# Softplus as one activation, row sums on TensorE, weights split with a scale from a bound

**Trace summary.** One profiled execution on the slowest core, in us unless ns is written; L12 is line 12 of the kernel. 1 busy time (PEld: TensorE's weight loads), 2 busy tenths in 40 slices (PEclk: granted clock), 3 DMA queues, 4 the chain that ended last, 5 costly groups with the idle time before them and its releaser, 6 DMA issues.

```text
span 179.4 us, 3667 instructions; the slowest of 8 cores (176.4 to 179.4 us)
## 1 busy us (share of the span) xinstructions
PE 168.2 (94%) x1269; PEld 113.7 (63%) x1269; DVE 147.8 (82%) x434; ACT 129.8 (72%) x234; POOL 96.7 (54%) x103
## 2 busy tenths in 40 slices
PE   7999998999879999999999999898997999999993
PEld 7998897855434555445455545554575697697793
DVE  1255999989948799989977799989999999988642
ACT  2315897999445999967785867664869889999740
POOL 1204664555526609779699887384672252725540
PEclk9999999999969999999999999999999999999999
DMA  5899300000302111522154124212020000001013
GB/s 127 163 248 338 145 0 0 5 0 0 62 0 59 29 31 29 92 59 59 34 87 87 30 59 60 38 37 46 0 62 2 0 5 0 0 0 62 7 51 117
DMA packets 20593, 10.01 MB, mean 56 GB/s; under 512 B 17888, under 2 KB 18400, under 8 KB 20576
## 3 DMA queue, kind: packets, MB, share of 16 engines
q1 hardware_dynamic: 20576, 9.78, 23.1%
HBM read 4.54 MB, written 1.05 MB: 31 GB/s over the span
## 4 chain that ended last, share of the span: by engine, by line
PE 59%; DVE 27%; issue 6%; ACT 3%; POOL 3%; DVEq 0%; POOLq 0%
PE ps_T L781 6%; PE ps_R L829 4%; PE ps_R L830 3%; PE ps_R L831 3%; PE ps_Z L829 3%; PE ps_Z L831 3%; PE ps_Z L830 3%; DVE norm_stats L336 3%; DVE rows L529 2%; DVE x L482 2%; PE ps_Q L849 2%; DVE state L474 2%; PE ps_H L829 2%; PE ps_Q L850 2%; PE ps_H L830 2%
## 5 line engine op out<-in xcount | busy, mean ns | idle before, releaser
L265 POOL TENSOR_TENSOR norm_rstd<-norm_var,minus_half 128x4 f32<-128x4 f32 (+1 forms) x18 | 17.7, 985 | 36.4 <-DVE norm_var L348 25.3
L291 POOL TENSOR_TENSOR state_lo<-state,state_hi 128x512 f16<-128x512 f32 x20 | 23.4, 1174 | 22.0 <-ACT state_hi L669 11.7
L296 POOL TENSOR_TENSOR kept<-zgate,state 128x512 f32<-128x512 f32 x20 | 25.5, 1273 | 5.5 <-ACT zgate L684 5.2
L620 ACT ACTIVATE rows<-x,norm_shift,norm_rstd 128x128 f32<-128x128 f32 x48 | 19.9, 485 | 5.6 <-POOL norm_shift L268 5.5
L678 ACT ACTIVATE rgate<-ps_R,brz,gscale 128x512 f32<-128x512 f32 x20 | 15.5, 775 | 6.2 <-PE ps_R L831 5.9
L336 DVE BATCH_NORM_STATS2 norm_stats<-x 128x6 f32<-128x128 f32 x64 | 14.1, 280 | 4.2 <-DMA x<-x_in 4.0
L449 DVE TENSOR_TENSOR agg_lo<-ps_Q,agg_hi 128x512 f16<-128x512 f32 x20 | 13.7, 686 | 4.2 <-ACT agg_hi L673 4.1
L684 ACT ACTIVATE zgate<-ps_Z,brz,gscale 128x512 f32<-128x512 f32 x20 | 15.6, 779 | 2.0 <-PE ps_Z L831 1.7
L673 ACT ACTIVATE agg_hi<-ps_Q 128x512 f16<-128x512 f32 x20 | 11.8, 592 | 5.4 <-PE ps_Q L850 5.4
L455 DVE SCALAR_TENSOR_TENSOR rgate<-ps_H,bhn,rgate 128x512 f32<-128x512 f32 x20 | 14.9, 746 | 0.9 <-ACT rgate L678 0.8
L849 PE MATMUL ps_Q<-pattern,node_hi 128*128 128x128 f16 x80 | 11.1, 219 | 2.8 <-issue 2.8
(11 more groups left out here) (304 smaller groups left out, 503.8 us busy)
## 6 DMA issues: line engine op xcount, KB each, us to landing
x<-x_in SPq DMA_DIRECT2D x4, 256.0 KB, 7.4
adjT<-adjT_in SPq DMA_DIRECT2D x4, 256.0 KB, 7.6
adj<-adj_in SPq DMA_DIRECT2D x4, 256.0 KB, 7.6
out<-hid SPq DMA_DIRECT2D x3, 256.0 KB, 2.5
fold_pack<-fold_in SPq DMA_DIRECT2D x1, 512.0 KB, 8.5
late_pack<-late_in SPq DMA_DIRECT2D x1, 448.0 KB, 8.4
node_hi<-state_hi SPq DMA_TRANSPOSE x16, 2.4
node_lo<-state_lo SPq DMA_TRANSPOSE x16, 2.5
```

What stands on the lines that cost most here:

```text
L265: nc.gpsimd.tensor_tensor(at(n.rstd, part), at(n.var, part), at(minus_half, part), ALU.pow)\
L291: nc.gpsimd.tensor_tensor(state_lo[g][:], state[g][:], state_hi[g][:], ALU.subtract).then_inc(state_ready, 1)
L296: nc.gpsimd.tensor_tensor(kept[g][:], zgate[g][:], state[g][:], ALU.mult).then_inc(kept_done, 1)
L620: last = nc.scalar.activation(of(rows, b), of(x, b), ACT.Relu, bias=n.shift[:, b:b + 1], scale=n.rstd[:, b:b + 1])
```

**Old kernel.**

| what | before |
|---|---|
| median of 3 runs | 181.06 us (180.99 to 182.35) |
| the profiled execution | 181.19 us |
| its span on the slowest core | 179.4 us (cores 176.4 to 179.4) |
| TensorE busy (PE) | 168.2 us, 94% |
| VectorE busy (DVE) | 147.8 us, 82% |
| ScalarE busy (ACT) | 129.8 us, 72% |
| GpSimd busy (POOL) | 96.7 us, 54% |
| the chain that ended last | PE 59%, DVE 27%, issue 6%, ACT 3%, POOL 3% |

**Computes.**

```python
h = relu(layernorm(x)); x = x + relu(concat(h, (adj / (rowsum(adj) + 1e-8)) @ h) @ weight + bias)      # L0
h = relu(layernorm(x))                                                                                # L1
for l in range(5):
    agg = (adj != 0).T @ (h @ weight[l])
    r, z = sigmoid(...), sigmoid(...)          # gates: agg @ w_ih.T + h @ w_hh.T + biases
    n = tanh(i_n + r * h_n)
    h = (1 - z) * n + z * h
x = x + h * nodemask
h = relu(layernorm(x)); xn = layernorm(h) * gamma + beta                                              # L2
x = x + softplus(xn @ W_self + (eye - s_out * adj * s_in) @ xn @ W_neigh)   # s: 1/sqrt of the column and row sums
h = relu(layernorm(x)); x = x + relu(((1 + eps) * h + adj @ h) @ W1 + b1) @ W2 + b2                   # L3
```

**Change tried.** Softplus is one activation that reads and writes the bank in PSUM, and one add follows. The row sums of the adjacency are products of its transpose with a column of ones. The scale is taken from a bound, 128 times the largest value of w_ih times the largest of the message weights, or the largest of w_hh if that is more; so it needs only the loaded weights, which are loaded right behind the first x. The folds stay in PSUM until they are split, without a copy. L3's first product is done in pieces of 128 columns. The banks and the order of work on every engine are set anew; the filler products go from 348 to 231. Of the order lists only parts are shown.

```diff
-GATE_TABLE, LOG_TABLE = "sigmoid_and_others", "natural_log_exp_and_others"
+GATE_TABLE, SOFT_TABLE = "sigmoid_and_others", "softplus"
...
-        ps_row, ps_peak = psR[0:1, 0:P], psR[:, P:P + 1]
+        ps_row, ps_peak = psR[0:1, 0:3 * P], psR[:, 3 * P:3 * P + 1]
         bank_of = {use: [bank[n] for n in names] for use, names in BANK_OF.items()}
+        def weights(n):
+            return hhT[:] if n == 0 else bank_of["fold"][n - 1][:, 0:GATES * P]
...
-            load_x(0)
-            load_adjT(0)
-            sp.dma_start(l0_pack[:], c["l0_in"]).then_inc(l0_loaded, 16)
-            load_adj(0)
-            sp.dma_start(fold_pack[:], c["fold_in"]).then_inc(fold_loaded, 16)
-            load_x(1)
-            sp.dma_start(wide[:, LAYERS, :], c["hhT_in"]).then_inc(hh_loaded, 16)
-            sp.dma_start(column_pack[:], c["columns_in"]).then_inc(columns_loaded, 16)
-            load_adjT(1)
-            load_adj(1)
-            load_x(2)
-            load_adjT(2)
-            load_adj(2)
-            load_x(3)
-            load_adjT(3)
-            load_adj(3)
-            sp.dma_start(late_pack[:], c["late_in"]).then_inc(late_loaded, 16)
+            load_x(0); load_fold(); load_hh(); load_columns(); load_l0(); load_adjT(0); load_x(1); load_adj(0); load_adjT(1); load_x(2); load_adj(1); load_adjT(2); load_adj(2); load_x(3); load_adjT(3); load_adj(3); load_late()
             turn_high(2); turn_low(2); turn_high(4); turn_low(4); turn_high(5); turn_low(5); turn_high(7); turn_low(7)
-            turn_high(8); turn_low(8); turn_low(9); turn_high(9); turn_high(10); turn_low(10); turn_high(11); turn_low(11)
-            turn_high(12); turn_low(12); turn_low(13); turn_high(13); turn_high(14); turn_low(14); turn_high(15)
+            turn_low(8); turn_high(8); turn_high(9); turn_low(9); turn_high(10); turn_low(10); turn_high(11); turn_low(11)
...
@@ -365,11 +370,10 @@
                   .then_inc(pattern_done, 1)
             def sum_rows(g):
-                dve.wait_ge(adj_loaded[g], 16)
-                nc.vector.tensor_reduce(at(sums, GROUPS[g]), graphs(across(adj, GROUPS[g])), AX, ALU.add).then_inc(row_summed, 1)
-                here = at(row_inv, GROUPS[g])
-                dve.wait_ge(row_summed, g + 1)
-                nc.vector.tensor_scalar(here, at(sums, GROUPS[g]), ROW_EPS, None, ALU.add).then_inc(row_safe, 1)
+                here, ps = at(row_inv, GROUPS[g]), bank_of["add_rows"][g]
+                dve.wait_ge(rows_added, g + 1)
+                nc.vector.tensor_scalar(here, ps[:, 0:GB], ROW_EPS, None, ALU.add).then_inc(row_safe, 1)
+                nc.vector.tensor_copy(at(sums, GROUPS[g]), ps[:, 0:GB]).then_inc(row_summed, 1)
                 dve.wait_ge(row_safe, g + 1)
                 nc.vector.reciprocal(here, here).then_inc(row_inv_done, 1)
...
-            def extreme_of_fold(l):
-                dve.wait_ge(copied, l + 1)
-                nc.vector.tensor_reduce(ext[:, l:l + 1], wide[:, l, :], AX, ALU.max, apply_absolute_value=True)\
-                  .then_inc(fold_extremes, 1)
+            def extreme_of_fold():
+                dve.wait_ge(fold_loaded, 16)
+                nc.vector.tensor_reduce(ext[:, 0:1], ihT, AX, ALU.max, apply_absolute_value=True)
+                nc.vector.tensor_reduce(ext[:, 1:2], fold_pack[:, GATES * P:], AX, ALU.max, apply_absolute_value=True)\
+                  .then_inc(fold_extreme, 1)
             def extreme_of_hh():
                 dve.wait_ge(hh_loaded, 16)
-                nc.vector.tensor_reduce(ext[:, LAYERS:LAYERS + 1], wide[:, LAYERS, :], AX, ALU.max,
-                                        apply_absolute_value=True).then_inc(hh_extreme, 1)
-            def extreme_of_all():
-                dve.wait_ge(fold_extremes, LAYERS)
-                dve.wait_ge(hh_extreme, 1)
-                nc.vector.tensor_reduce(ext[:, LAYERS + 1:LAYERS + 2], ext[:, 0:LAYERS + 1], AX, ALU.max)\
-                  .then_inc(extreme, 1)
+                nc.vector.tensor_reduce(ext[:, 2:3], hhT[:], AX, ALU.max, apply_absolute_value=True).then_inc(hh_extreme, 1)
             def peak_of_row():
                 dve.wait_ge(row_made, 1)
-                nc.vector.tensor_reduce(peak[:], ps_row, AX, ALU.max).then_inc(peak_made, 1)
+                nc.vector.tensor_reduce(peak[:], ps_row.rearrange("o (t p) -> o t p", p=P), AX, ALU.max).then_inc(row_peaks, 1)
+                dve.wait_ge(row_peaks, 1)
+                nc.vector.scalar_tensor_tensor(bound[:], peak[:, 0:1], float(P), peak[:, 1:2], ALU.mult, ALU.mult)\
+                  .then_inc(fold_bound, 1)
+                dve.wait_ge(fold_bound, 1)
+                nc.vector.tensor_tensor(bound[:], bound[:], peak[:, 2:3], ALU.max).then_inc(peak_made, 1)
             def scales():
                 dve.wait_ge(spread, 1)
                 nc.vector.tensor_scalar(top[:, 2:3].bitcast(I32), ps_peak.bitcast(I32), 0x7F800000,
                                         None, ALU.bitwise_and).then_inc(scale_link, 1)
                 dve.wait_ge(scale_link, 1)
-                nc.vector.tensor_scalar(top[:, 0:1], top[:, 2:3], 2.0 ** -60, None, ALU.max).then_inc(scale_link, 1)
+                nc.vector.tensor_scalar(top[:, 0:1], top[:, 2:3], 2.0 ** -60, 2.0 ** 100, ALU.max, ALU.min).then_inc(scale_link, 1)
                 dve.wait_ge(scale_link, 2)
                 nc.vector.reciprocal(top[:, 3:4], top[:, 0:1]).then_inc(scale_link, 1)
...
@@ -436,8 +441,8 @@
             def split_low(n):
                 l = SPLIT_ORDER[n]
                 dve.wait_ge(w_hi_done, n + 1)
-                nc.vector.scalar_tensor_tensor(w_lo[:, l, :], wide[:, l, :], wscale[:], w_hi[:, l, :],
-                                               ALU.mult, ALU.subtract).then_inc(w_lo_done, 1)
+                nc.vector.scalar_tensor_tensor(w_lo[:, l, :], weights(n), wscale[:], w_hi[:, l, :], ALU.mult, ALU.subtract)\
+                  .then_inc(w_lo_done, 1)
...
@@ -547,17 +552,11 @@
                 nc.vector.tensor_tensor(at(norm2.var, part), at(l2_mv, part)[:, :, 1], at(inner, part), ALU.add)\
                   .then_inc(norm2.var_ready, 1)
-            def add_relu(p):
-                part = PIECES[p]
-                dve.wait_ge(abs_done, p + 1)
-                nc.vector.scalar_tensor_tensor(across(x, part), seats(bank_of["l2_sum"][p], part), 0.0, across(x, part),
-                                               ALU.max, ALU.add).then_inc(relu_added, 1)
             def close2(p):
                 part = PIECES[p]
-                dve.wait_ge(relu_added, p + 1)
-                dve.wait_ge(log_done, p + 1)
-                nc.vector.tensor_tensor(across(x, part), across(x, part), across(soft, part), ALU.add).then_inc(x3_done, 1)
+                dve.wait_ge(soft_done, p + 1)
+                nc.vector.tensor_tensor(across(x, part), seats(bank_of["l2_sum"][p], part), across(x, part), ALU.add)\
+                  .then_inc(x3_done, 1)
             def statistics3(p):
                 dve.wait_ge(x3_done, p + 1)
...
@@ -578,32 +577,31 @@
                 nc.vector.tensor_tensor(across(out, part), seats(bank_of["project"][p], part), across(skip, part), ALU.add)\
                   .then_inc(out_done, 1)
-            constants(); statistics0(0); nonzero(0); sum_rows(0); statistics0(1); extreme_of_fold(0); sum_rows(1)
...
-            candidate(16); statistics_of_rows(0); reset(17); candidate(17); take_new(16); aggregate_low(18); update(16)
-            take_new(17); update(17); leave(1); reset(18); statistics2(1); candidate(18); clip(1); statistics_of_rows(1)
-            add_relu(0); take_new(18); keep_lapT(2); update(18); aggregate_low(19); close2(0); leave(2); statistics3(0)
-            reset(19); keep_lapT(3); candidate(19); statistics2(2); take_new(19); clip(2); update(19); statistics_of_rows(2)
-            leave(3); statistics2(3); add_relu(1); clip(3); statistics_of_rows(3); close2(1); statistics3(1); leave(4)
...
@@ -633,14 +631,13 @@
             def normal3(p):
                 norm(norm3, PIECES, p)
-            def copy_fold(l):
-                act.wait_ge(folded, l + 1)
-                nc.scalar.activation(wide[:, l, :], fold_bank[l][:, 0:GATES * P], ACT.Copy).then_inc(copied, 1)
             def split_high(n):
-                l = SPLIT_ORDER[n]
                 act.wait_ge(scales_ready, 1)
-                nc.scalar.activation(w_hi[:, l, :], wide[:, l, :], ACT.Copy, scale=wscale[:]).then_inc(w_hi_done, 1)
+                if n == 0:
+                    act.wait_ge(hh_loaded, 16)
+                else:
+                    act.wait_ge(folded, n)
+                nc.scalar.activation(w_hi[:, SPLIT_ORDER[n], :], weights(n), ACT.Copy, scale=wscale[:]).then_inc(w_hi_done, 1)
             def l0_rowsT(g):
...
@@ -708,15 +705,12 @@
                 act.wait_ge(l2_neigh_made, p + 1)
                 nc.scalar.activation(across(neigh, part), seats(bank_of["l2_products"][p], part), ACT.Copy).then_inc(l2_neigh_done, 1)
-            def logarithm(p):
```

(128 more changed lines are left out.)

133 lines of the change are left out of this document (55 added, 78 removed).

**Forecast.** VectorE was taken to bound 17 to 30 and 103 to 130 us, TensorE 50.5 to 103 us and after 151 us. Terms: 3.5 + 2.5 - 0.5 = 5.5 us, so 175.5 us, range 171.5 to 179.5.

**After the run.** Change in run time: -3.0%.

The kernel after takes 176.26 us (median of 4 runs), the kernel before 181.38 us in the same session: a ratio of 0.970, with a 95% interval from 0.964 to 0.976, so about 5.4 us less.

What follows compares the result with a forecast made beforehand.

Steps and rivals of the forecast that it cites:

- the opening: 17 to 30 us: fold extremes and row sums leave VectorE's chain, first gates stop waiting for the scale; net 3.5 us gained.
- The step that failed: Softplus in the second half: two VectorE adds of 0.685 us and earlier work save 2 us, the rest 0.5 us after 151 us.
- The middle: TensorE's full stretch, 50.5 to 103 us: the folds moved into it take back about 0.5 us.
- L3's product in 128 columns: L3's product done in 128 columns: claimed to move nothing.
- The rival named: 117 fewer filler products keep TensorE at half clock some 10 us more of its work: 183 us; chance of slower 0.07.

**Why the prediction was right, and where it was wrong.**

The forecast was 175.5 us by a sum of 3.5 us from the opening, 2 us from VectorE between 103 and 130 us, 0.5 us behind 151 us, less 0.5 us for folds moved into TensorE's full stretch. The time was 176.26 us, 3.0% less than before. The direction and the size were right, but the sum came out right partly by luck: it had the 2 us in the wrong place, and the end of the kernel gave far more than 0.5 us.

By the marks of the median core, the kernel after is 3.6 us ahead at the second GRU update, loses 0.8 us of it by the fifteenth and 1.4 us more by the last, and gains 4.6 us from there to the end: 6.0 us together.

**The main cause is softplus as one activation in a second half planned for it.** With the old three-activation softplus put back alone, in the kernel after, the time was that of before (ratio 0.9995 against 0.9699 with the change), 5.4 us more, of which about 1 us may be a slower opening in that run. ScalarE's one activation took 0.58 us where three took 0.60, 0.63 and 0.63 us, and these stood in line ahead of the tanh of the last GRU steps and then ahead of each of five pieces. Neither half of it is worth this much alone. The time from the last update to the end shows it best, as neither the opening nor its clock acts on it: 31.8 us before and with the new opening alone, 31.0 us with one activation in the old orders, 30.5 us with the new orders and banks but the old softplus, and 27.6 us with both. In the whole time, one activation on top of the new opening, with the old orders of the second half, gave 1.25% or 2.3 us (1.0013 to 0.9888); the new orders and banks gave the last 1.9% or 3.4 us (0.9888 to 0.9699), and without the new softplus they gave nothing (1.0013 to 0.9995). These steps are across sessions, each against before in its own, with intervals of about half a per cent, and the clock of the slowest core is in them. On cores at full clock the same three steps are 1.8, 1.7 and 3.0 us (178.4, 176.7, 175.0 and 172.0 us).

**The opening: right in its mechanism, wrong in what it pays.** The term said 3.5 us from VectorE's reductions and a scale that no longer stands behind five folds. The second update did come 3.6 us earlier (51.6 to 48.0 us on the median core). A delay of the opening does arrive at the end in the main: with 66 filler products put in front, the second update came 5.3 us later and the end 4.3 us. But the opening of after with the rest of before took as long as before (1.0013, 0.9975 to 1.0052). On cores at full clock it was 1.8 us faster (176.7 against 178.4 us); the slowest core lost this to TensorE's clock: 23 of 80 core spans had a mean under 0.995, 3.1 us longer than the others, and the slowest core was always one of them. In the traced execution the clock fell to half behind the wait for the first adjacency, and with that wait filled by 24 products none of 48 spans was low and the ratio was 0.9938. Within the opening, the row sums by products were worth 2.0 us (back on VectorE: 0.9812). The scale from a bound was not shown to pay alone: in before's order of loads, with 37 filler products dropped, it took 1.4% more, in part since the clock fell on 19 of 32 core spans.

**The step that failed: what softplus is worth and where.** The prediction took softplus as two adds of 0.685 us saved in VectorE's full stretch, with some of its work moved earlier, for 2 us. But TensorE was busy 25.68 of 27 us in that same stretch, almost as much as VectorE (25.82), and from the fifteenth to the last update the kernel after takes 1.4 us more than before (35.2 against 33.7 us), not less. Behind 151 us it gave the rest 0.5 us, since TensorE bounds the end. TensorE's share there, in the kernel before, was:

```profile
151.00:169.00 18.00, 17.25 (x117) 13.84 (x118) 15.98 (x67) 16.31 (x36) 8.36 (x13) 1.00 0.04 15
```

To read this as a bound was the mistake: from the last update to the end TensorE's stretch of before, 31.8 us, came down to 27.6 us. Of the 4.2 us, 2.4 us are real products that now stand ahead of the last update (26.4 to 24.0 us), since the second piece's x was ready 7.4 us earlier (151.4 to 144.0 us), and 1.6 us are filler that went. The prediction also left out ScalarE's in-order line between the gates, which is the path when the old softplus is put back (its three activations and two table loads filled 4.5 us there, all on the chain of waits).

**The middle: right.** From the second update to the fifteenth the kernel after takes 0.8 us more (61.2 against 60.4 us on the median core); the term was 0.5 us for the moved folds. TensorE's work there rose by 0.5 us.

**L3's product in 128 columns: it moves nothing, as the prediction said.** A group of four graphs took 0.86 us as one product of 512 columns and 0.89 us as four of 128, by the chains of waits of before and after. It was not tried alone.

**The rival named, half clock in the full middle stretch, did not come** (PEclk 1.00 there on the slowest core of after, 0.97 in before, where one core of eight had it in the profiled execution). The mechanism was real but stood elsewhere, in the opening, where filler had gone and TensorE waits for a transfer. The kernel after has it too: one of its eight cores in the profiled run. TensorE's clock has two levels in these traces, and this is the lower one (0.50, 1.2 GHz). The Trainium skill, in "TensorE: Matmul & The Clock Gate", section "What's actually happening", says that a gate sets the clock by how busy the engine has been recently; the rows agree, since the falls shown here stood behind stretches in which TensorE was mostly idle (busy 0.66 of 2 us in the opening, 1.82 of 4 us where a held bank stopped it).

**What stays open.** How the 3.4 us of the second half divide between the orders and the banks was not tried apart, nor were the new orders and banks run on the opening of before. Nor was the kernel after run with its opening's wait filled.

**What to carry to other kernels.**

A shorter operation on one in-order engine pays most where others stand in line behind it, and often only once the order and the buffers around it are planned for it: here one activation alone gave 0.3% (not clear of noise), cost 3.9% where its result held a bank too long, and without it the kernel with the new plan was 3.0% slower. Read a stretch with TensorE busy 96% as bound only after asking how much of it is filler, and whether work could have started earlier. And where the metric is the slowest of eight cores, look at the cores apart: a gain on the median core can be lost to a clock that falls on one of them.

**What the runs showed of the hardware.**

A very small VectorE operation can take as long as a GpSimd operation that runs beside it. In the kernel after, the line that makes 4 values per partition took 1.27 and 1.25 us in two places (0.16 us in the others), most of it on the chain of waits, and ended when GpSimd's product of 1.26 or 1.40 us, which had started just before it, ended. Where GpSimd's operation started just behind it (129.38 against 129.34 us), it took 0.16 us. The chain of waits of the kernel after:

```profile
114.32 1.19 DVE l_inner L536
115.51 0.60 DVE ps_T L467
...
141.92 1.17 DVE l_inner L536
143.09 0.78 DVE l_stats L543 x4
```

In the trace the GpSimd operations beside them end at 115.48 and 143.06 us, the VectorE ones at 115.51 and 143.09 us. The Trainium skill, in "SBUF — State Buffer", section "Who interferes with whom", calls the port pair that the two engines share an exclusive lock; both pairs of ends agree with that, and so does the third place.

Softplus from PSUM to PSUM costs ScalarE no more than a copy: 0.58 us for 128x512, where the copy of a bank took 0.60 us. Its table load took 1.28 us, as that of the logarithm.

A product with one column costs TensorE about as much as one with 128: by the groups of the kernel after, the row sums of four graphs took 1.0 us, and products of 128 columns for four graphs 1.1 to 1.3 us.

```profile
L831 PE MATMUL ps_Z<-ones,adjT 128*128 128x1 f32 x8 | 1.0, 240 | 0.0
```
